# Six PSUM banks for the ups of the last layer, and three router banks for its first ones

## The diff under test

Ups are placed by a table: the first seven in banks 0, 1, 5, 2, 3, 0, 1; up to step 1 and in the steps around a round whose gates come from TensorE in banks 0 and 1; otherwise in whichever of banks 0 to 5 was used longest ago. An up waits for the silu of the last up of its own bank, and, on a bank of the gates, for the weighings that read it. The transposes and the gates wait for silus of ups on their banks. In the lead the transposes, the first gates, the shared product and ScalarE's copies move a few ups later, and the shared silus go ahead of ScalarE's copy of the gates.

```diff
@@ -48,7 +48,8 @@
 LEAD1, CATCH_UP = 7, (*range(2, 10), 33, 34)
 SUMS_AT = 64
 NSPREAD = 3
-ODD_AT, COMB_AT, GATES_AT, SHARED_AT, HIGH_AT, GATES_NEXT_AT = 6, 7, 8, 10, 9, 12
+ODD_AT, COMB_AT, GATES_AT, SHARED_AT, HIGH_AT, GATES_NEXT_AT = 8, 8, 10, 12, 10, 13
+LEAD_BANKS = (0, 1, 5, 2, 3, 0, 1)
 SCALAR_FROM, HIGH_UPS_LATER = 5, 4
 GATE_SETS = ((0, 3), (3, 6), (6, 8))
 SIGMOID_ORDER = (1, 2, 0)
@@ -394,11 +395,38 @@
             before = 2 * LEAD1 + sum(3 if i in CATCH_UP else 4 for i in range(k))
             return min(before, 2 * UNITS1)
 
+        def gate_steps(k):
+
+            return any(k in (2 * r - 1, 2 * r, 2 * r + 1) for r in range(KT, ROUNDS1, KT))
+
+        def place_ups():
+
+            last_up, table = [-1] * 6, []
+            k = -1
+            for h in range(2 * UNITS1):
+                while h >= ups_before(k + 1):
+                    k += 1
+                if h < len(LEAD_BANKS):
+                    at = LEAD_BANKS[h]
+                else:
+                    at = min((0, 1) if k < 1 or gate_steps(k) else range(6), key=lambda b: last_up[b])
+                r = (k - 2) // (2 * KT) * KT
+                gated = at > 1 and k >= 1 and (last_up[at] < ups_before(2 * r - 1) if r > 0 else last_up[at] < 2 * LEAD1)
+                table.append((at, last_up[at], PER1 * (max(r, 0) + 1) if gated else 0))
+                last_up[at] = h
+            return table
+
+        def last_on_gate_banks(h):
+
+            return max(n for n in range(h) if up_place[n][0] > 1)
+
         def pairs_of(w):
 
             r, i = divmod(w, PER1)
             half, first = divmod(i, 2)
             return r, half, 2 * first
+
+        up_place = place_ups()
 
         def load_shifted(eng, b):
 
@@ -842,7 +870,7 @@
                 act.wait_ge(l1_up, 2 * w + i + 1)
                 if w >= NSILU:
                     act.wait_ge(l1_hw, w + 1 - NSILU)
-                act.activation(silus[w % NSILU][:, i * HALF:(i + 1) * HALF], bank[i], ACT.Silu).then_inc(l1_silu, 1)
+                act.activation(silus[w % NSILU][:, i * HALF:(i + 1) * HALF], bank[up_place[h][0]], ACT.Silu).then_inc(l1_silu, 1)
 
             def high1(w):
                 act.wait_ge(l1_hw, w + 1)
@@ -875,9 +903,8 @@
                 if h < len(GATE_SETS):
                     prob_middle(h)
                 if h == COMB_AT - 1:
+                    shared_silus()
                     copy_combT()
-                if h == COMB_AT:
-                    shared_silus()
                 if h == HIGH_AT:
                     high1(0)
                     high1(1)
@@ -1581,6 +1608,7 @@
             def turn_comb1():
                 pe.wait_ge(keys_ready, len(GATE_SETS))
                 pe.wait_ge(prob_ready, len(GATE_SETS))
+                pe.wait_ge(l1_silu, 5)
                 for n, (t0, t1) in enumerate(GATE_SETS):
                     pe.wait_ge(parts1_ready, n + 1)
                     for t in range(t0, t1):
@@ -1590,6 +1618,7 @@
 
             def turn_odd():
                 pe.wait_ge(odd_ready, 1)
+                pe.wait_ge(l1_silu, 3)
                 for t in range(NT):
                     last = nc.tensor.transpose(bank[4 + t // 4][0:KE, (t % 4) * P:(t % 4 + 1) * P], odd_gates[:, t, :], ident)
                     if t % 4 == 3:
@@ -1609,10 +1638,16 @@
                 r, half, pair = pairs_of(w)
                 if w % PER1 == 0 and i == 0:
                     pe.wait_ge(l1_up_split, 2 * (r + 1))
-                if w >= 1:
-                    pe.wait_ge(l1_silu, 2 * (w - 1) + i + 1)
+                at, prior, weighed_units = up_place[h]
+                if prior >= 0:
+                    pe.wait_ge(l1_silu, prior + 1)
+                elif at in (2, 3):
+                    pe.wait_ge(prob_ready, len(GATE_SETS))
+                    pe.wait_ge(keys_ready, at - 1)
+                if weighed_units:
+                    pe.wait_ge(l1_hw, weighed_units)
                 c = slice((pair + i) * P, (pair + i + 1) * P)
-                three(bank[i], (up_hi[r % NUP][:, c], up_lo[r % NUP][:, c]), cols(half), True, True).then_inc(l1_up, 1)
+                three(bank[at], (up_hi[r % NUP][:, c], up_lo[r % NUP][:, c]), cols(half), True, True).then_inc(l1_up, 1)
 
             def gates1(w):
                 r, half, _ = pairs_of(w)
@@ -1623,6 +1658,8 @@
                     pe.wait_ge(combT1_act, 1)
                 else:
                     pe.wait_ge(l1_hw, w if half == 1 else w - PER1 * (KT - 1))
+                    if w >= PER1 and half == 0:
+                        pe.wait_ge(l1_silu, last_on_gate_banks(ups_before(w // 2)) + 1)
                 c = slice(half * HALF, (half + 1) * HALF)
                 for g in range(ROW_GROUPS):
                     k = slice(g * CELL, g * CELL + 3 * EC)
```

## The computation

```python
probs = sigmoid(x @ router_w.T + expert_bias)
top_w, top_idx = top_k(probs, 8)
combine = scatter(2.5 * top_w / (sum(top_w) + 1e-9))   # rows x 160
h1  = silu(einsum('th,eih->eti', x, w_gate))           # "ups", 64 wide per expert
h1w = h1 * combine.T[:, :, None]                       # "weighing"
routed = einsum('eti,ehi->th', h1w, w_down)            # "downs"
shared = silu(x @ w_gate_shared.T) @ w_down_shared.T
out = routed + shared
```

## Baseline

| what | value |
|---|---|
| median of 3 runs | 418.17 us (417.67 to 420.25) |
| the profiled execution: its own time / span | 420.99 us / 419.2 us |
| TensorE, VectorE, ScalarE, GpSimd busy, share of the span | 92%, 84%, 65%, 32% |
| last layer, first up / last down | 170.5 us / about 412 us of the span |
| 220 to 240 us: TensorE / VectorE busy | 18.92 / 19.39 us |
| 240 to 260 us: TensorE / VectorE busy | 18.34 / 19.60 us |
| 280 to 300 us: TensorE / VectorE busy | 20.00 / 17.88 us |
| 360 to 380 us: TensorE / VectorE busy | 18.97 / 18.18 us |

### Its profile

The page is one execution under the profiler, slowest core; times in us unless marked ns, Lnnn a source line. Parts: engine busy times, 40 slices in busy tenths (PEclk is TensorE's granted clock), DMA queues, the critical chain, the costliest instruction groups (busy, mean ns, idle before and its releaser), DMA issues.

```text
span 419.2 us, 5422 instructions
## 1 busy us (share of the span) xinstructions
PE 387.3 (92%) x1740; PEld 282.8 (67%) x1740; DVE 351.3 (84%) x482; ACT 271.7 (65%) x418; POOL 135.5 (32%) x126
## 2 busy tenths in 40 slices
PE   0789999999899899799998989999999999999996
PEld 0667776766564346577876768778877788768784
DVE  2888878887895547876899999989999899999996
ACT  1652545653457762877866777788878787686772
POOL 3144466532021694450231133324322143320000
PEclk9999999999999999899999999999999999999999
DMA  6401111113021033039996698568896779992831
GB/s 190 148 2 38 38 41 38 42 52 101 0 50 27 8 98 99 0 98 216 219 214 155 145 223 191 144 163 188 205 199 150 174 175 204 200 200 45 194 68 51
DMA packets 26300, 50.20 MB, mean 120 GB/s; under 512 B 2447, under 2 KB 6567, under 8 KB 26271
## 3 DMA queue, kind: packets, MB, share of 16 engines
q1 hardware_dynamic: 24759, 47.99, 49.7%
q10 hardware_dynamic: 1512, 1.86, 1.5%
HBM read 48.04 MB, written 1.02 MB: 117 GB/s over the span
## 4 chain that ended last, share of the span: by engine, by line
PE 58%; DVE 16%; issue 11%; ACT 8%; DMA 4%; ACTq 1%; POOL 1%; DVEq 0%; SPq 0%; POOLq 0%
PE psum L1278 16%; PE psum L1280 14%; PE psum L1279 14%; DVE hw L1234 4%; DMA gate<-gate_dram 3%; ACT stacks L851 2%; PE psum L1481 2%; ACT par_hi L851 2%; PE psum L1448 2%; PE psum L1521 1%; DVE xn L924 1%; DVE values_room L1234 1%; DVE stacks L1012 1%; DVE stats L912 1%; PE psum L1382 1%
## 5 line engine op out<-in xcount | busy, mean ns | idle before, releaser
L1278 PE MATMUL psum<-xT_hi,w_hi 128*128 128x512 f32 x224 | 93.3, 416 | 6.1 <-ACT silu_out L845 2.7
L1280 PE MATMUL psum<-xT_hi,w_lo 128*128 128x512 f32 x224 | 89.4, 399 | 0.0
L1279 PE MATMUL psum<-xT_lo,w_hi 128*128 128x512 f32 x224 | 89.0, 397 | 0.0
L1238 DVE TENSOR_TENSOR stacks<-hw,stacks 128x1024 fp32r<-128x1024 f32 x40 | 58.4, 1461 | 6.9 <-ACT stacks L851 6.6
L560 POOL TENSOR_TENSOR w_lo<-raw,w_hi 128x512 fp32r<-128x512 f32 x15 | 25.1, 1671 | 111.6 <-ACT w_hi L860 111.6
L1278 PEld LDWEIGHTS psum<-xT_hi,w_hi 128*128 128x128 f32 x224 | 42.2, 189 | 28.0 <-issue 6.3
L851 ACT ACTIVATE stacks<-hw 128x1024 fp32r<-128x1024 f32 x40 | 42.4, 1060 | 22.5 <-DVE hw L1234 22.5
L1280 PEld LDWEIGHTS psum<-xT_hi,w_lo 128*128 128x128 f32 x224 | 42.4, 189 | 10.0
L1279 PEld LDWEIGHTS psum<-xT_lo,w_hi 128*128 128x128 f32 x224 | 42.6, 190 | 7.5
L1278 PE MATMUL psum<-stacks,h_all 128*128 128x512 f32 x96 | 38.1, 396 | 0.3 <-DVE stacks L1238 0.3
L1280 PE MATMUL psum<-stacks,h_all 128*128 128x512 f32 x96 | 37.8, 394 | 0.0
(11 more groups left out here) (269 smaller groups left out, 833.0 us busy)
## 6 DMA issues: line engine op xcount, KB each, us to landing
raw<-w_in SPq DMA_DIRECT2D x20, 512.0 KB, 4.3
turned<-gate_dram SPq DMA_DIRECT2D x20, 512.0 KB, 8.1
more_room<-gate_dram SPq DMA_DIRECT2D x20, 512.0 KB, 9.1
gate<-gate_dram SPq DMA_DIRECT2D x20, 512.0 KB, 10.8
raw<-w_in SPq DMA_DIRECT2D x8, 384.0 KB, 3.1
par<-split_in ACTq DMA_DIRECT2D x1, 528.0 KB, 8.9
resid<-x SPq DMA_DIRECT2D x1, 512.0 KB, 4.0
gate_dram<-gate_rows SPq DMA_DIRECT2D x1, 480.0 KB, 3.3
```

Of the source, the lines that this page charges most:

```text
L1238: dve.tensor_tensor(h1_lo[w % NH1], weighed[w % NHW], h1_hi[w % NH1].bitcast(F32), ALU.subtract)\
L1278: mm(dst, wh, rh, start=start, stop=False)
L1279: mm(dst, wh, rl, start=False, stop=False)
L1280: return mm(dst, wl, rh, start=False, stop=stop)
```

## Forecast, written ahead of the run

TensorE was taken to set the pace in most stretches of the last layer, VectorE with ScalarE in the others. Gains of 1.3 + 1.5, about 2.8 us, lead from 418.2 to 415.4 us, range 411.8 to 418.8.

## Measured

The edit saved 0.6% of the run time.

| | before | after |
|---|---|---|
| median of 9 runs | 417.8 us | 416.14 us (414.61 to 417.55) |
| ratio, 95% interval | | 0.994 (0.9911 to 0.9968) |
| profiled execution, time / span | 420.99 / 419.2 us | 417.55 / 415.8 us |
| first up of the last layer | 170.47 us | 170.69 us |
| first weighing, after the first up | 11.75 us | 10.93 us |

The kernel is 0.6% faster, about 2.5 us (1.3 to 3.7) by the ratio; the two medians differ by 1.66 us (two of the nine executions before took 421.8 us). By that count nearly the whole gain of the profiled executions stands already at the third low part: 22.63 - 20.16 = 2.47 us.

The account below looks back on a forecast made before the run.

Parts of the forecast that it names:

- The first term: Start of the last layer: third low part about 2 us earlier with high clock, 0.3 us with lowered; about 1.3 us on average.
- the second term: Last layer, 230 to 280 us: six banks let TensorE pass late silus (waits 1.1 and 0.6 us); about 1.5 us kept.
- The second price: Behind the third up's 2.11 us wait, matmuls start 0.43 us apart, the lower of the two clock levels.
- A new hole of about 2 us: Ahead of the transposes: the eighth up needs the sixth silu, some 4 us behind the first, leaving about 2 us idle.
- The first weighing, forecast 0.4 us earlier: Start of the last layer: with the new hole, first gates and first weighing (182.22) come only about 0.4 us earlier.
- The slower way: Last layer: clock falls in the new hole (+2 us), ups on gate banks wait for weighings (+1 us, two periods): 421 us.

## Afterwards

### Why the prediction was right, and where it was not

The forecast, 415.4 us with a range from 411.8 to 418.8, held the time: 416.14 us, a ratio of 0.994 (0.9911 to 0.9968), about 2.5 us where 2.8 were forecast. The sum was near, its two terms were not, so its closeness is luck. The first term, 1.3 us for the start of the layer, was too small; the second, 1.5 us for a ring of six banks later, stood for something that hardly exists.

**Main cause.** The gain is made in the first 20 us of the last layer, where fourteen ups (three matmuls each) run ahead of the first down; call this the lead. The stamp that counts is VectorE's third low part, on which the downs of the third unit wait. Counted from the layer's first up, it came 2.47 us earlier in the profiled executions (22.63 and 20.16 us), and with the changed lead alone, all later ups back on two banks, it came as early (20.15 us) and the kernel ran at 0.9953 of the time before (0.9926 to 0.998). Of the 2.47 us, 1.32 are TensorE's clock, which no longer falls behind an idle stretch, and 1.15 are work that moves forward. Up to 335 us nothing of size is won or lost behind that point.

**The first hole and the clock.** The prediction said that the 2.11 us wait of the third up for the first silu costs twice, once as idle time and once as half speed behind it. The second price was real by itself. With the hole filled by nine matmuls that nobody reads, no useful work was done earlier, and still the third low part came 1.32 us sooner, because TensorE stayed at 2.4 GHz. In the profile before, it was granted 0.50 to 0.68 from 175 to 179 us, behind the idle time. The Trainium skill ("TensorE: Matmul & The Clock Gate", Part 1, What's actually happening) says that the array's clock has two such states, 1.2 and 2.4 GHz, set by how busy it has been recently; the matmul starts 0.43 and 0.23 us apart agree. The fall is not certain: with the hole kept, two profiles (the kernel before, and the ring alone) show it and one (the new order alone) does not. Over the timed runs the mean granted clock was 0.9927 before (35 runs) and 0.9919 with the ring alone (12), which keep the hole, and 0.9956 with the hole filled (10), 0.9956 with the new lead alone (12) and 0.9961 with the full change (9), which do not. The fall in the profile before cost 1.71 us of full clock between 175 and 179 us (0.32 + 0.50 + 0.50 + 0.39), or 0.0041 of the span; 0.0029 / 0.0041 is 0.7, so by this estimate the clock falls in about seven executions of ten. (The estimate takes the fall at 25 to 32 us, ahead of the change and in these means too, to be equally frequent in both.) That makes 0.9 us on average out of the 1.32, and the fill was measured at 0.9978 (0.9954 to 1.0002), 0.9 us.

**The second hole.** A new hole of about 2 us was forecast ahead of the transposes, with odds near even that it lowers the clock; for that the first term was lowered from 2 us to 1.3. The hole came, 1.32 us long, and the clock did not fall behind it in either of the two profiles that have it (the full change, and the new lead alone); their mean granted clocks over the timed runs, given above, are as high as with the first hole filled. That lowering was the larger part of the first term's error. The first weighing, forecast 0.4 us earlier, came 0.82 us earlier. Where such a hole is longer the fear is right: with the new banks but the old places of the transposes, TensorE waited 2.04 us there for VectorE's gates, the clock fell in that profile, and the kernel gained nothing (1.0012, 0.9984 to 1.004).

**The rest of the lead.** What is left, 2.47 - 1.32 = 1.15 us, needs the five banks of the first ups and the new order of issue together. With the clock up, the third low part stood at 21.31 us with neither, at 21.18 us with the new order alone, at 21.24 us with the new banks alone, and at 20.15 us with both. The second and third of these are one execution each; they are read from their traces. The traces show how. In the new order two more ups precede the first gates and one more silu precedes ScalarE's first copies of high parts, so six silus and not seven stand between its second and third copy, and the third low part waits 1.02 us for that copy instead of 1.96. From the first weighing to the third low part it is 9.2 us in every profile with the new order and 10.9 us in every one with the old. By itself that is paid for: the first weighing comes 1.5 us later (11.96 against 10.44 us). The five banks (the third to fifth ups, numbered two to four in the prediction, go to banks 5, 2 and 3) put those ups into time in which TensorE had nothing to do, so the first weighing comes at 10.93 us.

**The ring.** The step that failed is the second term: "behind these TensorE is the limit for a hundred microseconds, so about 1.5 us is kept". With six banks (the ring) TensorE's silu waits of 1.1 and 0.6 us did vanish, but the downs behind them then waited 1.5 us in all for VectorE's low parts, 0.85 us for the first, which started no earlier than the lead had already brought it. The ring alone, with the old lead, ran at 0.9984 (0.9957 to 1.001), and a low part 144 us after the third came 0.32 us earlier there, 0.14 us in the full change. What the chain of waits had shown through TensorE behind 246 us was a pace that VectorE and TensorE kept together; here nothing came back when only one of the two waited less.

**The sum, put right.** On average over executions the start of the layer gives 0.9 + 1.15, about 2.1 us, where 1.3 were forecast, and the ring 0.1 to 0.3 us, where 1.5 were. This estimate of 2.2 to 2.4 us lies well within the measured 1.3 to 3.7.

**The slower way** that was named, a clock that falls in the new hole and ups that wait for weighings on gate banks, to 421 us, did not come. No wait of an up for a weighing shows among TensorE's waits between 200 and 390 us after the change.

**Left open.** The profiled execution before lost 0.90 us to a late transfer of gates near 365 us, the changed one did not. Four of six kernels without the ring have such a wait (0.90 to 1.30 us), neither of the two with it. The transfer was issued at the same time in all eight, 157.1 to 157.4 us after the third low part; in the four it took 13.7 to 14.7 us, in the other four no transfer of gates between 335 and 372 us took over 13.2, so what differs is how long it took. Eight profiles do not tell whether the ring has a part in that. If it has, it would be worth some 0.7 us more, the mean of these waits over the six; the measured times are too wide to exclude it.

### What to carry to other kernels

Price a hole in front of dense matmuls by what happens behind it as well: here 2.11 us of idle time cost another 1.32 us on the path where the clock fell behind it, and matmuls that nobody reads bought that back. A wait that ends on one engine is worth only the distance to the next wait: before taking credit for a freed buffer, look which engine ends the wait behind it, and how far its stamps move. Buffers that let work run ahead pay only if the order of issue also has work to run; banks without the order and order without the banks brought 0.1 us each, both 1.15.

### What was not expected of the hardware

Whether a hole lowers the clock differs between executions: behind the same 2.11 us hole the granted clock was between 0.50 and 0.76 for some four microseconds in two profiles and 1.00 in a third, and it stayed at 1.00 behind a hole of 1.32 us in two profiles. In the profile before, the fall came only about 1 us after the work had begun again at 174.24 us (0.23 us between starts up to 175.28 us, 0.43 us from 175.62); with the ring alone it came at once (0.41 us between starts from the second matmul on). Nor is such a hole needed: in the profile after the clock fell at 27 us, though TensorE shows as busy throughout from 16 to 27 us. One execution's profile can therefore show 1.3 us that the next one does not have.
